# A two-layer decoder on one core: bfloat16 parts in the first feed-forward, cross projections moved into the quantisation, GpSimd given work during attention two

**Profile.** How to read it: one execution, slowest core, us unless ns; L and a number is a source line. 1 busy time by engine, 2 the same in 40 slices (tenths; PEclk the granted TensorE clock), 3 DMA queues, 4 the chain that set the end, 5 groups by cost and what they waited for, 6 DMA issues and landing times.

```text
span 2215.8 us, 67209 instructions
## 1 busy us (share of the span) xinstructions
PE 1883.7 (85%) x30476; PEld 1198.7 (54%) x30476; DVE 1466.9 (66%) x2013; ACT 1042.7 (47%) x1856; POOL 66.1 (3%) x43
## 2 busy tenths in 40 slices
PE   2269999999859999799999996799999999992796
PEld 1226666666436666555545443356666666651696
DVE  4758888888455555422312436789999999957797
ACT  3417777777722322311100003168888888892332
POOL 1000000000000000000131002000000000000000
PEclk8559999999969999899999998789999999996898
DMA  3021111111011111200000000200101111010000
GB/s 129 0 44 24 31 31 31 32 31 32 3 72 45 59 44 59 86 0 0 0 0 0 1 0 1 40 16 16 30 16 30 25 21 29 17 51 1 1 0 39
DMA packets 24042, 60.33 MB, mean 27 GB/s; under 512 B 13416, under 2 KB 13928, under 8 KB 22888
## 3 DMA queue, kind: packets, MB, share of 16 engines
q1 hardware_dynamic: 23784, 56.38, 10.6%
HBM read 29.99 MB, written 2.10 MB: 14 GB/s over the span
## 4 chain that ended last, share of the span: by engine, by line
PE 74%; DVE 16%; ACT 5%; issue 4%; DVEq 1%; DMA 1%; POOL 0%; SPq 0%; ACTq 0%
PE ps L472 13%; PE ps L493 11%; PE ps L509 11%; DVE mxp L1377 5%; PE ps L608 4%; PE ps L630 4%; PE ps L926 4%; PE ps L663 4%; ACT arena L1005 3%; PE ps L802 3%; PE ps L739 3%; PE ps L704 2%; PE ps L713 2%; PE ps L671 2%; PE ps L437 1%
## 5 line engine op out<-in xcount | busy, mean ns | idle before, releaser
L1005 ACT ACTIVATE arena<-ps 128x512 f32<-128x512 f32 x1472 | 780.2, 568 | 300.3 <-PE ps L493 197.9
L1377 DVE TENSOR_REDUCE mxp<-ps 128x1 f32<-128x1024 f32 (+4 forms) x896 | 824.4, 953 | 146.4 <-PE ps L478 65.3
L493 PE MATMUL ps<-arena 99*32 99x512 bf16 (+3 forms) x5888 | 560.0, 369 | 10.9 <-ACT arena L1005 9.5
L509 PE MATMUL ps<-arena 128*32 128x128 f32 (+3 forms) x11776 | 560.1, 265 | 0.1
L472 PE MATMUL ps<-arena 97*32 97x512 bf16 (+4 forms) x6656 | 470.6, 356 | 70.5 <-DVE mxp L1377 55.6
L509 PEld LDWEIGHTS ps<-arena 128*32 128x32 f32 x11776 | 318.8, 110 | 164.8 <-issue 2.0
L472 PEld LDWEIGHTS ps<-arena 97*32 97x32 bf16 x6656 | 162.7, 98 | 204.0 <-DVE mxp L1377 120.5
L493 PEld LDWEIGHTS ps<-arena 99*32 99x32 bf16 x5888 | 156.9, 94 | 63.7 <-ACT arena L1005 34.0
L608 PE MATMUL ps<-arena 128*128 128x512 f32 (+1 forms) x256 | 93.8, 520 | 7.8 <-DVE X L1478 5.8
L630 PE MATMUL ps<-arena 128*128 128x256 f32 (+1 forms) x416 | 92.7, 380 | 1.6 <-ACT arena L1074 1.6
L926 PE MATMUL ps<-arena 128*128 128x128 f32 x768 | 91.9, 277 | 0.1
(11 more groups left out here) (209 smaller groups left out, 1894.7 us busy)
## 6 DMA issues: line engine op xcount, KB each, us to landing
arena<-arena SPq DMA_DIRECT2D x288, 64.0 KB, 2.5
arena<-in_mask SPq DMA_DIRECT2D x16, 800.5 KB, 4.4
arena<-arena SPq DMA_DIRECT2D x96, 52.0 KB, 2.2
arena<-in_w_lin SPq DMA_DIRECT2D x1, 4096.0 KB, 12.3
arena<-in_w_ff SPq DMA_DIRECT2D x1, 2304.0 KB, 8.7
X<-in_x SPq DMA_DIRECT2D x1, 2048.0 KB, 7.8
arena<-arena SPq DMA_DIRECT2D x128, 2.0 KB
out_x<-X SPq DMA_DIRECT2D x1, 2048.0 KB, 6.3
```

What stands on the lines that cost most here:

```text
L493: last = pe.matmul(o[G * g:G * g + G, lo:QC], KT[h % NB][0:KROWS, P * j + G * g:P * j + G * g + G], QT[h % NB][0:KROWS, c * QC + lo:c * QC ...
L509: last = pe.matmul(o[G * g:G * g + G, P * c + G * b0:P * c + P], V[h % 2][:, j, :], Pr[u % 4].rearrange("p (b g i) -> p b g i", b=4, g=4)[ ...
L1005: act.activation(Pr[u % 4][:, lo:QC], SU[u % 2][:, lo:QC], ACT.Exp, scale=A["scale"]).then_inc(A["pr"], 1)
L1377: dve.tensor_reduce(mxp[:, t, a0 // 1024:a0 // 1024 + 1], o[:, 0:w], AX.X, ALU.max).then_inc(RW.free, 1)
```

**Starting point.**

| what | before |
|---|---|
| time, median of 3 | 2214.18 us (2213.6 to 2220.83) |
| profiled execution, its own time | 2217.61 us |
| its span | 2215.8 us |
| TensorE busy | 1883.7 us (85%) |
| VectorE busy | 1466.9 us (66%) |
| ScalarE busy | 1042.7 us (47%) |
| GpSimd busy | 66.1 us (3%) |
| mean granted TensorE clock | 0.927 |

**Task.**

```python
x = _layernorm(x + _L0_attn_ref(x, Wq, Wk, Wv, Wp, q_gain))   # causal, 16 heads of 16, ternary weights, int8-like inputs
x = _layernorm(x + _L0_xattn_ref(x, ctx_1024, Wq, bq, Wk, bk, Wv, bv, mask))  # one head of 256, 1601 keys
x = _layernorm(x + _L0_ffn_ref(x, w_gate, w_up, w_down))
x = _layernorm(x + _L1_attn_ref(x, Wq, Wk, Wv, proj, Wo, bo))  # linear attention with relu features
x = _layernorm(x + _L1_xattn_ref(x, ctx_1024, mask, q_w, q_b, k_w, k_b, v_w, v_b))  # 16 heads of 16, 1601 keys
x = _layernorm(x + _L1_ffn_ref(x, w1, conv_w, conv_b, w2))
...
def _L0_ffn_ref(x, w_gate, w_up, w_down):      # the weights are integers from -127 to 127
    ...
    gate = jnp.einsum('bsd,hd->bsh', x, wg)    # 256 -> 768
    up = jnp.einsum('bsd,hd->bsh', x, wu)      # 256 -> 768
    h = jax.nn.silu(gate) * up
    return jnp.einsum('bsh,dh->bsd', h, wd)    # 768 -> 256
...
# _L1_ffn_ref: 256 -> 1024, a depthwise convolution of 3 taps over the rows, silu, 1024 -> 256;
# both weights are made ternary by their mean magnitude, both inputs are quantised row by row
```

**Modification.** Six things change. The first feed-forward's weights are converted to bfloat16 (they are integers, so this is exact), and its two inputs, x and h, are each split into three bfloat16 parts; each float32 product becomes three bfloat16 products into the same bank, and the splitting is done by ScalarE and VectorE. Its chunks are interleaved: the transposes of the next chunk and the down products of the previous one stand between the gate and up products. The keys and most values of the cross attention are made before the quantised output's transposes are waited for, the last values behind the projection; ScalarE copies them and GpSimd adds the bias. In attention two VectorE takes the weights' sums and scales during heads 3 and 4, GpSimd makes the ternary weights and diagonals, and GpSimd adds each head's output to X. The queries and keys of the first heads are loaded with fewer waits ahead of them. Buffers in SBUF are laid out anew.

```diff
@@ SyncE: loads of the first heads' operands @@
-            sp_.wait_ge(s["pads"], 13)
+            RA.emptied(sp_, "qk0", 3)
+            keys0(0)
+            keys0(1)
             RA.all_emptied(sp_, "qk0")
+            load_queries(S0, 0)
+            load_queries(S0, 1)
+            load_queries(S0, 2)
+            keys0(2)
+            sp_.wait_ge(s["pads"], 13)
             operands(S0, keys0)
...
-            sp_.wait_ge(s["low_done"], 5 + 16)
-            operands(S1, keys1)
-
+            sp_.wait_ge(s["low_done"], 5 + 8)
+            for h in range(NB):
+                keys1(h)
+            sp_.wait_ge(s["low_done"], 5 + 12)
+            for h in range(NB):
+                load_queries(S1, h)
             RD.all_emptied(sp_, "v1")
             sp_.dma_start(w1, a["w1"]).then_inc(s["ld_ff1"], 16)
...
+            operands(S1, keys1)
@@ TensorE: attention two @@
+                        if not A["causal"] and (h, u) == (4, 20):
+                            weight_totals()
+                        if not A["causal"] and (h, u) == (5, 1):
+                            pe.wait_ge(s["ralpha_ready"], 1)
@@ TensorE: between attention one and the cross attention @@
+            def cross_inputs(name, first, last_):
+                for n, (j, x0, x1) in enumerate(VX[first:last_]):
+                    b = RA.to_fill(pe, name, n)
+                    for k in range(KD):
+                        last = pe.matmul(b[:, x0:x1], ctxT[:, k, P * j:P * j + P], wx0[:, 2, k, x0:x1],
+                                         start=k == 0, stop=k == KD - 1)
+                    last.then_inc(RA.full, 1)
+
+            pe.wait_ge(s["ld_wx"], 144)
+            pe.wait_ge(s["ld_ctx"], 16)
+            for o in range(KD):
+                for c in range(4):
+                    w = min(512, CP - 512 * c)
+                    b = RA.to_fill(pe, "kT", 4 * o + c)
+                    for k in range(KD):
+                        last = pe.matmul(b[:, 0:w], wx0[:, 1, k, P * o:P * o + P], ctxT[:, k, 512 * c:512 * c + w],
+                                         start=k == 0, stop=k == KD - 1)
+                    last.then_inc(RA.full, 1)
+            cross_inputs("vxa", 0, 10)
+
             pe.wait_ge(s["yi_ready"], 1)
             transpose_tiles("yiT", xi, bf=True)
...
+            cross_inputs("vxb", 10, CT + 1)
             transpose_tiles("xT0", X, normed=0)
...
+            RA.all_emptied(pe, "xT0")
+            pe.wait_ge(s["v0_ready"], 2)
@@ TensorE: the first feed-forward @@
+            def gate_up(i, m):
+
+                e = M0 * i + m
+                if e >= 2:
+                    pe.wait_ge(s["gu_ready"], e - 1)
+                for w, o in ((wg, bank[4 + 2 * (m % 2)]), (wu, bank[5 + 2 * (m % 2)])):
+                    for k in range(KD):
+                        for n in range(3):
+                            last = pe.matmul(o, w[:, k, P * m:P * m + P], x3[n][:, k, 512 * i:512 * i + 512],
+                                             start=k == 0 and n == 0, stop=k == KD - 1 and n == 2)
+                last.then_inc(s["h_ready"], 1)
+
+            def ff0_down(i, half):
+
+                pe.wait_ge(s["hl_done"], M0 * i + M0)
+                for q in (2 * half, 2 * half + 1):
+                    o = RD.to_fill(pe, "down", 4 * i + q)
+                    for m in range(M0):
+                        for n in range(3):
+                            last = pe.matmul(o[:, 0:D], h3[i % 2][n][:, m, P * q:P * q + P], wd[:, m, :],
+                                             start=m == 0 and n == 0, stop=m == M0 - 1 and n == 2)
+                    last.then_inc(RD.full, 1)
+
+            pe.wait_ge(s["w_conv"], 1)
+            ff0_transposes(0)
+            for i in range(4):
+
+                pe.wait_ge(s["xl_done"], 2 * i + 2)
+                for m in range(M0):
+                    gate_up(i, m)
+                    if m == 0 and i < 3:
+                        ff0_transposes(i + 1)
+                    if m in (2, 3) and i:
+                        ff0_down(i - 1, m - 2)
...
+            ff0_down(3, 0)
+            ff0_down(3, 1)
@@ ScalarE: the first feed-forward @@
+            for e in range(4 * M0 + 2):
+                i, m = e // M0, e % M0
+                if e < 4 * M0:
+
+                    act.wait_ge(s["h_ready"], e + 1)
+                    act.activation(sg[e % 2], bank[4 + 2 * (m % 2)], ACT.Silu,
                                    scale=1.0 / 127.0).then_inc(s["sg_ready"], 1)
+                if 1 <= e <= 4 * M0:
+                    h_high(e - 1)
+                if e >= 2:
+                    h_middle(e - 2)
+                if i < 3 and m == 1:
+                    x_high(2 * i + 2)
+                    x_high(2 * i + 3)
+                if i < 3 and m in (2, 3):
+                    x_middle(2 * i + m)
@@ GpSimd: attention two @@
+            def add_head(h):
+
+                pool.wait_ge(s["yh1"], h + 1)
+                if h:
+                    pool.wait_ge(s["y_used"], h)
+                d = slice(h * DH, h * DH + DH)
+                pool.tensor_tensor(X[:, :, d], X[:, :, d], Y[:, :, d], ALU.add).then_inc(s["y_used"], 1)
...
+            for h in range(5):
+                add_head(h)
+            pool.wait_ge(s["y_used"], 5)
+            pool.wait_ge(s["ralpha_ready"], 1)
+            for i, (w, t) in enumerate(((w1, w1t), (w2, w2t))):
+                prepared(pool.tensor_scalar(w, w, ralpha[:, 4 + i:5 + i], 1.0, ALU.mult, ALU.min))
+                prepared(pool.tensor_scalar(w, w, -1.0, MAGIC, ALU.max, ALU.add))
+                prepared(pool.tensor_scalar(t, w, MAGIC, None, ALU.subtract))
+            prepared(pool.tensor_scalar(taps, taps, alpha[:, 4:5], None, ALU.mult))
...
+            for h in range(5, H):
+                add_head(h)
@@ VectorE: attention two @@
+            def weight_sums():
+                dve.wait_ge(s["ld_ff1"], 64)
+                for i, w in enumerate((w1, w2)):
+                    dve.tensor_reduce(asum[:, 4 + i:5 + i], w, AX.XY, ALU.add,
+                                      apply_absolute_value=True).then_inc(s["w1abs"], 1)
...
+                        if not A["causal"] and (h, u) == (3, 12):
+                            weight_sums()
+                        if not A["causal"] and (h, u) == (4, 32):
+                            weight_scales()
@@ VectorE: the first feed-forward @@
+            def h_value(e):
+
+                m = e % M0
+                dve.wait_ge(s["sg_ready"], e + 1)
+                if e >= 2:
+                    dve.wait_ge(s["hr_done"], e - 1)
+                stt(hval[e % 2], bank[5 + 2 * (m % 2)], 1.0 / 127.0, sg[e % 2], ALU.mult,
+                    ALU.mult).then_inc(s["gu_ready"], 1)
+
+            def h_rest(e):
+                i, m = e // M0, e % M0
+                dve.wait_ge(s["hh_done"], e + 1)
+                if e >= 2:
+                    dve.wait_ge(s["hl_done"], e - 1)
+                tt(hrest[e % 2], hval[e % 2], h3[i % 2][0][:, m, :], ALU.subtract).then_inc(s["hr_done"], 1)
+
+            def h_low(e):
+                i, m = e // M0, e % M0
+                dve.wait_ge(s["hm_done"], e + 1)
+                tt(h3[i % 2][2][:, m, :], hrest[e % 2], h3[i % 2][1][:, m, :],
+                   ALU.subtract).then_inc(s["hl_done"], 1)
...
+            for e in range(4 * M0 + 2):
+                i, m = e // M0, e % M0
+                if e < 4 * M0:
+                    h_value(e)
+                if 1 <= e <= 4 * M0:
+                    h_rest(e - 1)
+                if e >= 2:
+                    h_low(e - 2)
+                if i < 3 and m == 1:
+                    x_rest(2 * i + 2)
+                    x_rest(2 * i + 3)
+                if i < 3 and m in (2, 3):
+                    x_low(2 * i + m)
+                if 1 <= i < 4 and m in (2, 3):
+                    for q in range(2):
+                        ff0_add(4 * (i - 1) + 2 * (m - 2) + q)
@@ VectorE: behind attention two @@
-            with dve.Fori(0, T // 4) as i:
-                x, y = X[:, bass.ts(i, 4), :], Y[:, bass.ts(i, 4), :]
-                tt(x, x, y, ALU.add).then_inc(s["y_used"], 1)
-                dve.wait_ge(s["y_used"], i + 1)
-                for q in range(4):
-                    statistics(4 * i + q)
+            dve.wait_ge(s["y_used"], H)
+            for t in range(T):
+                statistics(t)
             layernorm(5)
-
-
-            dve.wait_ge(s["ld_ff1"], 64)
-            for i, w in enumerate((w1, w2)):
-                dve.tensor_reduce(asum[:, 4 + i:5 + i], w, AX.XY, ALU.add,
-                                  apply_absolute_value=True).then_inc(s["w1abs"], 1)
...
-            to_ternary(w1, ralpha[:, 4:5])
-            to_ternary(w2, ralpha[:, 5:6])
...
-            for tap in range(3):
-                ins = tt(tap_diag[:, tap, :, :], across(identf[:, :], [P, M1, P], 1),
-                         across(taps[:, tap, :], [P, M1, P], 2), ALU.mult)
```

(144 more changed lines are left out.)

90 lines of the change are left out of this document (40 added, 50 removed).

**After the run.** Run time went down by 2.8%.

| | before | after |
|---|---|---|
| time, median | 2214.62 us (2213.6 to 2220.83, 4 runs) | 2155.16 us (2149.3 to 2155.5, 4 runs) |
| ratio | | 0.972 (95% interval 0.9695 to 0.9744) |
| span of the profiled execution | 2215.8 us | 2153.6 us |
| TensorE, VectorE busy | 1883.7, 1466.9 us | 1863.2, 1490.9 us |
| ScalarE, GpSimd busy | 1042.7, 66.1 us | 1073.2, 130.4 us |

The account below looks back on a forecast made before the run. TensorE was taken to set the pace wherever the change acts, except behind attention two, where VectorE does. The terms were summed as 35 + 20 + 20 + 6 - 3 = 78 us saved, so 2136 us, range 2122 to 2154.

Parts of the forecast that it names:

- First feed-forward: First feed-forward: three bfloat16 passes replace four float32 ones, 25.5 us a chunk instead of 32.7, TensorE still binding; 35 us saved.
- the earlier start: First feed-forward: with the weight conversion gone from the path, products start about 7 us earlier.
- 3 back: First feed-forward: the last split adds about 3 us.
- Cross projections: Cross attention's projections: they need about 20 us, 2 more than the quantisation stretch has; 20 us saved.
- Start of attention one: Attention one's operand loads: it waited for DMA until 125.58, queries could land near 119.5; 6 us saved.
- Behind attention two: After attention two: everything from 2027.12 to 2043.60 leaves the path, 16.5 us, adding of Y another 3.5; 20 us saved.
- Cost in attention two: One head of attention two: VectorE, busy 31.95 of 35 us, also takes sums of 4.40 us; 3 us lost.
- the way to a slower kernel: Attention two: GpSimd holds VectorE off SBUF, maxima set 41 us a head, 16 heads lose 90 us, 2226 us; slower 0.02.

**Why the prediction was right in its direction and 19 us short of the time.**

The kernel took 2155.16 us (2149.3 to 2155.5 in four runs) where 2136 was forecast and 2214.62 stood before; that is the upper edge of the forecast's range of 2122 to 2154. The forecast was a sum of five terms; four held within 3 us, and the fifth, a cost, was six times too small. The terms below are differences between the two profiled executions, which lie 62.2 us apart.

- **First feed-forward, 35 us forecast, 32.4 measured.** The step was that three bfloat16 passes take the place of four float32 ones, with TensorE the limit. It held: 15.54 us instead of 20.61 for gate and up of a chunk, 8.03 instead of 10.62 for down, 30.6 us in four chunks. With a fourth product put back alone, the kernel took 2187.42 us, 32.3 more. The forecast's own terms (7.2 us for each of four chunks, 7 for the earlier start, 3 back) add to 33, not to the 35 that it wrote. Not foreseen: the products now start behind a gap, and their first 12 instructions took 5.21 us instead of 2.59 at a granted clock of 0.60; and the last down products waited 5.0 us for the last split where 3 was forecast, then took 9.95 us instead of 8.0, at a granted clock of 0.78. The Trainium skill, on the page "FP8 and Floating Point Precision", section "TensorE Precision Notes", gives float32 as four passes, built from high and low halves. The trace agrees: a float32 product of 512 columns took 0.86 us, four times a bfloat16 one of 0.215 us.
- **Cross projections, 20 us forecast, 17.9 measured.** The step was that the keys and values of the cross attention fit into VectorE's quantisation of attention one's output but for 2 us. They began as attention one ended and ran until 615.16, while VectorE had written the quantised output at 611.9: 3.3 us over. Another part was missed: ScalarE copies the last values, and only then loads the table for the square root, 1.28 us that stood on the path at 640.15 and had not before. No run put the projections back alone; the 17.9 us are read from the two traces.
- **Start of attention one, 6 us forecast, 6.2 measured.** The first product came at 119.34 instead of 125.58. In the kernel before, the chain of waits goes through GpSimd's memsets until 116.14 and then eleven DMA issues of about 0.6 us each; in the kernel after, through five such issues from 113.59 on and no memset. No run put this back alone.
- **Behind attention two, 20 us forecast, 21.3 measured.** The sums, weights and diagonals left the path, and so did the adding of Y. With weights and diagonals made there again, 10.8 us of it came back.
- **Cost in attention two, 3 us forecast, 17.6 measured: the step that failed.** It counted VectorE's sums and nothing of GpSimd's work. Even the sums didn't follow from their figures: 4.40 us into the 3.05 that VectorE is idle in a head leave 1.35, and 3 was written. That GpSimd can hold VectorE was named as the way to a slower kernel, but for the maxima, in all heads; these were never held, 824.6 us in sum against 824.4. The kernel before showed what is held: in one layer norm, small TENSOR_SCALARs of VectorE took 1.97 us instead of 0.41 beside GpSimd's memsets of 1.8 us. What waited was one CAST of 128x16 elements, 6.39 us instead of 0.17, behind a GpSimd instruction of 7.16 us, and one multiplication, 2.15 instead of 0.42. TensorE stood still for 6.2 us behind the CAST and came back at a granted clock of 0.69 in the next 7 us. Together 11.8 us. With GpSimd's instructions cut into pieces of 256 columns alone, the two took 0.17 and 0.42 us, the loss was 0.1 us and the kernel took 2144.7. The sums and scales cost 5.9 us and not 3: the sums are one block of 4.39 us, TensorE runs dry behind it, and the granted clock fell to 0.88 and 0.87 in the next two stretches of 7 us. With the sums spread in eight pieces alone, that cost was 2.9 us; the kernel took 2150.04, partly because the collision with GpSimd then cost 8.2 us and not 11.8.

So the main cause of the 59.5 us (62.2 in the profiled executions) is three stretches in which work left TensorE's or VectorE's path: 32.4 us by fewer passes in the first feed-forward, 21.3 behind attention two, 17.9 by projections made during a quantisation, with 6.2 at the start. The main reason why the gain isn't 17.6 us larger is that work put beside attention two gave that much back. For the making of the weights alone the account is even: with it on VectorE behind attention two the kernel took 2153.65 us, the same as with it on GpSimd.

**What to carry to other kernels.**

Work given to GpSimd beside a busy VectorE is to be cut so that no instruction is long: the total didn't matter here (55 us in pieces cost 0.1 us, in part because the CAST met the seam of two pieces), one instruction of 7.16 us cost over 8. Before such a move, list which small VectorE instructions on the path to TensorE can be held, not only how much of VectorE's time there is; a trace may already show one beside other work of GpSimd, as here the TENSOR_SCALARs beside memsets, 8.5 us in the kernel before and after. And price a block put into a tight loop by more than its length: TensorE ran dry behind a block of 4.39 us and came back at a granted clock of 0.87, and the head lost 5.3 us; with the block spread it lost 2.4.

**What the runs showed of the hardware that was not expected.**

- GpSimd took 7.16 and 7.09 us for a `tensor_scalar` with two operations on 128x2048 float32, VectorE 1.29 and 1.23 us for the same in the kernel before: more than five times as long. Cut into eight, GpSimd's first took 8.98 us, so each of the seven further instructions costs about 0.26 us.
- A stop of TensorE of 6.2 us was followed by a stretch of 7 us with 128 instructions in place of 184, at a mean granted clock of 0.69, then one of 7 us at 1.00.
- What holds a VectorE instruction with two SBUF inputs was not settled. The multiplication into Y took 2.15 us beside a GpSimd TENSOR_TENSOR of 1.90 us, and its usual 0.42 us where it started 0.38 us before the end of a GpSimd TENSOR_SCALAR; a TENSOR_TENSOR of 128x16 wholly inside a GpSimd TENSOR_SCALAR of 0.85 us took 0.28 us instead of 0.17, so it did not wait for it.
- GpSimd's memsets of 32x2048 bfloat16, 1.8 us each, held VectorE's TENSOR_SCALARs in the layer norm ahead of attention two: 1.70 us instead of 0.17, and four times 1.97 us instead of 0.41.
